# Output projection by Strassen's seven products, with the residual moved into the gate stage

**Trace summary.** One profiled execution on the slowest core, in us unless ns is written; L12 is line 12 of the kernel. 1 busy time (PEld: TensorE's weight loads), 2 busy tenths in 40 slices (PEclk: granted clock), 3 DMA queues, 4 the chain that ended last, 5 costly groups with the idle time before them and its releaser, 6 DMA issues.

```text
span 880.5 us, 10883 instructions
## 1 busy us (share of the span) xinstructions
PE 844.2 (96%) x4177; PEld 710.9 (81%) x4177; DVE 296.9 (34%) x365; ACT 134.0 (15%) x179; POOL 136.9 (16%) x75
## 2 busy tenths in 40 slices
PE   5982999999999999999999999999999989999998
PEld 4851888888888999888888888888888778888886
DVE  3753332333321479303030303030305932222221
ACT  3421010100010234201120112010102210000000
POOL 4430332233222000000000000000000312222221
PEclk9995899999999999999999999999999999999999
DMA  8735763445447983002020212111115434444441
GB/s 255 194 132 158 201 168 90 127 125 139 120 120 176 228 202 70 23 26 72 25 71 29 67 36 59 42 53 46 50 59 174 139 131 144 147 148 148 146 149 50
DMA packets 74439, 99.96 MB, mean 114 GB/s; under 512 B 8280, under 2 KB 55816, under 8 KB 74408
## 3 DMA queue, kind: packets, MB, share of 16 engines
q1 hardware_dynamic: 73232, 98.70, 39.7%
q10 hardware_dynamic: 1032, 0.63, 0.2%
q0 software_dynamic: 144, 0.21, 0.1%
HBM read 63.45 MB, written 36.06 MB: 113 GB/s over the span
## 4 chain that ended last, share of the span: by engine, by line
PE 91%; DVE 4%; DMA 2%; SPq 1%; issue 1%; ACT 0%; DVEq 0%; ACTq 0%
PE ps L1123 90%; DVE w_t L984 1%; SPq L357 1%; DMA lora_b_scratch<-lb_c_lo 1%; DVE w_lo L1005 1%; DMA raw<-in_L_ffn_w 0%; DVE z L891 0%; DMA lb<-lora_b_scratch 0%; DVE h_lo L1075 0%; DMA lora_b_scratch<-lbs_lo 0%; DVE lb_c_lo L909 0%; DMA gate_t<-in_L_ffn_gate 0%; PE ps L1175 0%; ACT L646 0%; DVE mix L858 0%
## 5 line engine op out<-in xcount | busy, mean ns | idle before, releaser
L1123 PE MATMUL ps<-c_hi,w_hi 128*128 128x512 f32 x512 | 199.3, 389 | 0.0
L1123 PE MATMUL ps<-c_lo,w_hi 128*128 128x512 f32 x512 | 199.2, 389 | 0.0
L1123 PE MATMUL ps<-c_hi,w_lo 128*128 128x512 f32 x512 | 199.2, 389 | 0.0
L607 POOL TENSOR_TENSOR res<-x_in,b_s 128x1024 f32<-128x1024 f32 x16 | 51.6, 3228 | 531.3 <-DMA b_s<-in_L_ffn_b 410.0
L1123 PEld LDWEIGHTS ps<-c_hi,w_hi 128*128 128x128 f32 x512 | 96.1, 188 | 20.0
L1123 PEld LDWEIGHTS ps<-c_lo,w_hi 128*128 128x128 f32 x512 | 96.1, 188 | 20.0
L1123 PEld LDWEIGHTS ps<-c_hi,w_lo 128*128 128x128 f32 x512 | 96.1, 188 | 19.8
L1047 DVE SCALAR_TENSOR_TENSOR h_s<-ps,b_s,silu_s 128x512 f32<-128x512 f32 x32 | 24.0, 750 | 248.8 <-PE ps L1123 248.8
L1123 PE MATMUL ps<-w_hi,h_hi 128*128 128x512 f32 x256 | 100.3, 392 | 3.1 <-DVE w_lo L1005 3.1
L1123 PE MATMUL ps<-w_hi,h_lo 128*128 128x512 f32 x256 | 100.3, 392 | 0.0
L1123 PE MATMUL ps<-w_lo,h_hi 128*128 128x512 f32 x256 | 100.2, 391 | 0.0
(11 more groups left out here) (125 smaller groups left out, 740.2 us busy)
## 6 DMA issues: line engine op xcount, KB each, us to landing
raw<-in_L_ffn_w SPq DMA_DIRECT2D x96, 128.0 KB, 3.2
x_scratch<-x_t SPq DMA_DIRECT2D x16, 516.0 KB, 2.7
x_scratch<-x_t SPq DMA_DIRECT2D x128, 64.5 KB, 2.4
x<-x_scratch SPq DMA_DIRECT2D x32, 258.0 KB, 5.9
x_in<-x_scratch SPq DMA_DIRECT2D x16, 516.0 KB, 5.3
x_in<-in_x SPq DMA_DIRECT2D x16, 512.0 KB, 4.2
h_scratch<-h_s SPq DMA_DIRECT2D x32, 256.0 KB, 2.2
h_in<-h_scratch SPq DMA_DIRECT2D x16, 512.0 KB, 4.6
```

The source lines that it names most:

```text
L607: pool.tensor_tensor(res[s][:, :].rearrange("p (b h q) -> p h q b", h=2, q=4), blocks(x1_in[s]), b3_s[:, :].rearrange("p (b h q) -> p h q ...
L1123: return pe.matmul(o, l, r, start=start, stop=stop)
```

**Starting point.**

- time, median of 3 runs: 882.82 us (881.65 to 883.0)
- profiled execution: its own time, and its span: 882.35 us, 880.5 us
- TensorE busy, span: 844.2 us (96%)
- VectorE / ScalarE / GpSimd busy: 296.9 / 134.0 / 136.9 us
- 660 to 700 us: TensorE, VectorE busy, granted clock: 40.00, 29.54 us, 1.00
- 700 to 720 us: the same: 16.89, 9.88 us, 0.91
- 720 to 860 us: the same, data moved: 140.00, 33.50 us, 1.00, 141 GB/s
- first and last matmul of the output projection: starts at 698.01 us, ends at 877.32 us

**Reference program.**

```python
x = x + ffn0(mix0(x, cond, ...), ...)          # first layer
c = conv1(x, cond, ...)                         # second layer, grouped convolution
x12 = jnp.einsum('bsk,mk->bsm', c, w12) + b12   # gate stage
x1, x2 = jnp.split(x12, 2, axis=-1)
x4 = silu(x1) * x2                              # h in the kernel
out = x + jnp.einsum('bsm,nm->bsn', x4, w3) + b3   # output projection and residual
```

**Patch.** Two tiles (256 rows) of h become one unit, seen as a 2 x 2 block matrix A, with 512 inner features on each side; w3 turned is a 2 x 2 block matrix B of 512 x 512 blocks. The output is made from seven block products instead of eight, each 4 x 3 matmuls of 128x512. VectorE makes four sums of blocks of h for each unit (S1 to S4) and, once, four sums of blocks of w3 (T1 to T4). Three banks hold the products of a unit; a bank keeps accumulating after VectorE has added its partial value to the residual, and `w` and `x` are added to several output blocks. The residual x1 + b3 is now made by VectorE in gate steps 0 to 3 into a new scratch tensor, and loaded from there; GpSimd has no part in the output stage. All of w3 is turned in gate steps 6 and 7. Inner feature numbering changes in w12, b12 and w3. The product of `n = 1` (w) ends before `n = 2` (x again) begins.

```diff
-            w12_v = w12.rearrange("(h m b j) l -> h j b m l", h=2, m=4, b=32, j=NJ)
+            w12_v = w12.rearrange("(h m j b) l -> h j b m l", h=2, m=4, j=NJ, b=32)
...
+            store_h(NJ - 1, 0)
+            store_h(NJ - 1, 1)
             sp.wait_ge(h_stored[0], 16 * NJ)
+            sp.wait_ge(w3_sum_made, 4)
             load_h(0, 0)
-            load_x1(0, 0)
+            store_h(NJ - 1, 2)
+            sp.wait_ge(r_stored, 16 * TILES)
+            sp.wait_ge(g2_mm, 4 * NJ + 4)
+            load_res(0, 0)
+            store_h(NJ - 1, 3)
             load_h(1, 1)
+            load_res(1, 1)
...
+            def rows_of_out(u, s, last=False):
+                store_tile(u, s, 0, u * 7 + 6)
+                store_tile(u, s, 1, u * 7 + 7)
+                if not last:
+                    sp.wait_ge(o_mm, u * 7 + 7)
+                    load_h(u + 2, s)
+                    sp.wait_ge(out_stored[s], (u - s) * 16 + 32)
+                    load_res(u + 2, s)
...
-                act.dma_start(b12_s[:, :, :], b12.rearrange("(h p j) -> p h j", h=2, j=NJ)).then_inc(b12_in, 16)
+                for m in range(4):
+                    for h in range(2):
+                        act.dma_start(b12_s[32 * m:32 * m + 32, h, :],
+                                      b12.rearrange("(h m j b) -> h m b j", h=2, m=4, j=NJ)[h, m]).then_inc(b12_in, 16)
...
+            def h_sums(u, s):
+                a11, a12 = h_f[s][:, 0:QH, 0, :], h_f[s][:, QH:, 0, :]
+                a21, a22 = h_f[s][:, 0:QH, 1, :], h_f[s][:, QH:, 1, :]
+                s1, s2, s3, s4 = [hs_f[s][:, n] for n in range(4)]
+                dve.tensor_tensor(s1, a21, a22, ALU.add).then_inc(hs_made, 1)
+                dve.tensor_tensor(s3, a11, a21, ALU.subtract).then_inc(hs_made, 1)
+                dve.wait_ge(hs_made, u * 4 + 1)
+                dve.tensor_tensor(s2, s1, a11, ALU.subtract).then_inc(hs_made, 1)
+                dve.wait_ge(hs_made, u * 4 + 3)
+                dve.tensor_tensor(s4, a12, s2, ALU.subtract).then_inc(hs_made, 1)
...
+            ADDS = (("x", 0, 0), ("w", 0, 0), ("x", 0, 1), ("y", 1, 1), ("x", 1, 1), ("y", 0, 1), ("x", 1, 0))
+            PARTIAL = {1: 0, 4: 3, 5: 2}
+            def add(u, s, n, loaded=None):
+                b, a, half = ADDS[n]
+                if n == 0:
+                    dve.wait_ge(res_loaded[s], loaded)
+                if n in PARTIAL:
+                    dve.wait_ge(out_made, u * 7 + PARTIAL[n] + 1)
+                dve.wait_ge(o_mm, u * 7 + n + 1)
+                cols = res[s][:, a, half * HALF:(half + 1) * HALF]
+                dve.tensor_tensor(cols, bank(OUT_BANK[b] + s), cols, ALU.add).then_inc(out_made, 1)
...
             hidden(7, 2)
+            dve.wait_ge(g2_mm, 4 * NJ + 3)
+            dve.wait_ge(h_loaded[0], 16)
+            h_sums(0, 0)
+            h_lo_tile0(0, 0)
+            h_lo_tile1(0, 0)
+            w3_lo_part(B22, 5)
+            w3_lo_part(T3, 6)
+            h_lo_sums(0, 0, 0)
+            h_lo_sums(0, 0, 1)
             hidden(7, 3)
+            w3_lo_part(T4, 7)
+            add(0, 0, 0, 32)
+            add(0, 0, 1)
+            def rest_of_unit(u, s, loaded):
+                dve.wait_ge(h_loaded[1 - s], loaded)
+                h_sums(u + 1, 1 - s)
+                add(u, s, 2)
+                h_lo_tile0(u + 1, 1 - s)
+                add(u, s, 3)
+                h_lo_tile1(u + 1, 1 - s)
+                add(u, s, 4)
+                h_lo_sums(u + 1, 1 - s, 0)
+                add(u, s, 5)
+                h_lo_sums(u + 1, 1 - s, 1)
+                add(u, s, 6)
...
+            def out_product(o, left, right, first):
+                for k in range(QH):
+                    (l_hi, l_lo), (r_hi, r_lo) = left(k), (right[1][:, k, :], right[2][:, k, :])
+                    for n, (l, r) in enumerate(((l_hi, r_hi), (l_hi, r_lo), (l_lo, r_hi))):
+                        last = pe.matmul(o, l, r, start=first and k == 0 and n == 0, stop=k == QH - 1 and n == 2,
+                                         skip_group_check=True)
+                last.then_inc(o_mm, 1)
...
+                out_product(x, a11, B11, True)
+                w3_ready(2)
+                out_product(w, a12, B21, True)
+                pe.wait_ge(h_lo_made, u * 4 + 3)
+                w3_ready(4)
+                pe.wait_ge(out_made, u * 7 + 1)
+                out_product(x, s2, T2, False)
+                out_product(y, s1, T1, True)
+                pe.wait_ge(h_lo_made, u * 4 + 4)
+                w3_ready(6)
+                pe.wait_ge(out_made, u * 7 + 3)
+                out_product(x, s3, T3, False)
+                pe.wait_ge(out_made, u * 7 + 4)
+                out_product(y, s4, B22, False)
+                w3_ready(7)
+                pe.wait_ge(out_made, u * 7 + 5)
+                out_product(x, a22, T4, False)
...
-            pe.wait_ge(h_made, 4 + 4 * (NJ - 1) + 2)
+            pe.wait_ge(h_made, 4 + 4 * NJ)
```

More of the change, by code:

```diff
@@ L165, in layered_kernel, with w3_slot @@
-        x1_in = [at(f"x1_in{s}", [P, 2, HB + 1], 72 + 4.0625 * s) for s in range(2)]
-        res = [at(f"res{s}", [P, NL], 16 + 4 * s) for s in range(2)]
-        b3_s = at("b3_s", [P, NL], 24)
+        x1_in = at("x1_in", [P, 2, HB + 1], 182.25)
+        r_t = at("r_t", [P, NL], 186.3125)
+        b3_s = at("b3_s", [P, NL], 190.3125)
+        QH = KT // 2
+        UNITS = TILES // 2
+        w3_n1 = at("w3_n1", [P, NJ, HALF], 182.25)
+        w3_n2 = at("w3_n2", [P, NJ, HALF], 166.25)
+        def w3_slot(name, lo_kb, hi_kb, whole=None):
+            return (at(f"{name}_f", [P, QH, HALF], lo_kb)[:, :, :] if whole is None else whole,
+                    at(f"{name}_hi", [P, QH, HALF], hi_kb, F32R), at(f"{name}_lo", [P, QH, HALF], lo_kb, F32R))
@@ new lines, in layered_kernel @@
+        B11 = w3_slot("w3_b11", 182.25, 64, w3_n1[:, 0:QH, :])
+        B21 = w3_slot("w3_b21", 190.25, 72, w3_n1[:, QH:, :])
+        B12 = w3_n2[:, 0:QH, :]
+        B22 = w3_slot("w3_b22", 174.25, 96, w3_n2[:, QH:, :])
+        T1, T2 = w3_slot("w3_t1", 0, 80), w3_slot("w3_t2", 8, 88)
+        T3, T4 = w3_slot("w3_t3", 16, 32), w3_slot("w3_t4", 24, 40)
+        h_f = [at(f"h_f{s}", [P, NJ, 2, P], (166.25, 112)[s]) for s in range(2)]
+        h_lo = [at(f"h_lo{s}", [P, NJ, 2, P], (166.25, 112)[s], F32R) for s in range(2)]
@@ new lines, in layered_kernel @@
+        hs_f = [at(f"hs_f{s}", [P, 4, QH, P], (104, 120)[s]) for s in range(2)]
+        hs_lo = [at(f"hs_lo{s}", [P, 4, QH, P], (104, 120)[s], F32R) for s in range(2)]
+        h_hi0 = [at(f"h_hi0{s}", [P, NJ, P], (199.75, 136)[s], F32R) for s in range(2)]
+        h_hi1 = [at(f"h_hi1{s}", [P, QH, P], (203.75, 140)[s], F32R) for s in range(2)]
+        hs_hi = [at(f"hs_hi{s}", [P, 4, QH, P], (152.25, 128)[s], F32R) for s in range(2)]
+        res = [at(f"res{s}", [P, 2, NL], 48 + 8 * s) for s in range(2)]
@@ L238, in layered_kernel @@
         h_loaded = [sem(f"h_loaded{s}") for s in range(2)]
-        x1_loaded = [sem(f"x1_loaded{s}") for s in range(2)]
+        x1_loaded, r_made, r_stored = sem("x1_loaded"), sem("r_made"), sem("r_stored")
+        w3_hi_made, w3_lo_made, w3_sum_made = sem("w3_hi_made"), sem("w3_lo_made"), sem("w3_sum_made")
+        hs_made = sem("hs_made")
         h_hi_made, h_lo_made = sem("h_hi_made"), sem("h_lo_made")
-        res_made = sem("res_made")
+        res_loaded = [sem(f"res_loaded{s}") for s in range(2)]
         o_mm = sem("o_mm")
@@ L474, in store_h, with load_x1, store_r @@
                              h_s[rb][:, :]).then_inc(h_stored[rb], 16)
-            with sp.Fori(0, NJ - 1) as j:
+            def load_x1(t):
+                sp.wait_ge(r_made, t + 1)
+                sp.dma_start(slots(x1_in), x1_dram[ds(t * P, P), :]).then_inc(x1_loaded, 16)
+            def store_r(t):
+                sp.wait_ge(r_made, t + 2)
+                sp.dma_start(r_dram[ds(t * P, P), :], r_t[:, :]).then_inc(r_stored, 16)
+            sp.wait_ge(conv_mm, NB)
+            sp.dma_start(b3_s[:, :], b3.partition_broadcast(P)).then_inc(b3_in, 16)
+            sp.wait_ge(c_taken, NB + 8)
+            with sp.Fori(0, 4) as j:
+                load_w12(j + 1)
+                for rb in range(RB):
+                    load_x1(j * 4 + rb)
+                    store_h(j, rb)
+                    store_r(j * 4 + rb)
+            with sp.Fori(4, NJ - 2) as j:
                 load_w12(j + 1)
@@ L490, in _, with load_h, load_res @@
             load_w3(2)
             load_w3(3)
-            sp.wait_ge(g2_mm, 4 * NJ + 1)
+            store_h(NJ - 2, 2)
+            store_h(NJ - 2, 3)
+            for c in range(4, 8):
+                load_w3(c)
+            def load_h(u, s):
+                sp.dma_start(h_f[s][:, :, :, :].rearrange("p j t r -> p j (t r)"),
+                             h_dram[:, :, ds(u * 2 * P, 2 * P)].rearrange("j p r -> p j r")).then_inc(h_loaded[s], 16)
+            def load_res(u, s):
+                for a in range(2):
```

(184 more changed lines are left out.)

43 lines of the change are left out of this document (13 added, 30 removed).

**After the run.** Change in run time: -2.3%.

The changed kernel takes 862.82 us (median of 4 runs, 859.09 to 863.9) where the kernel before takes 882.91 us (4 runs, 881.65 to 883.38): a ratio of 0.9768, 95% interval 0.9742 to 0.9795, or 20.1 us less. The profiled execution is the fastest of them, 859.09 us with a span of 857.3 us.

The account below looks back on a forecast made before the run. TensorE was taken to bound the output stage. Terms of -21.8 (matmuls), -3.1 (old stall), +3 (bubble) and +7 us (waits for h) summed to -14.9 us, giving 868 us, range 859 to 877.

Parts of the forecast that it names:

- The bound: Output stage: TensorE bounds it with matmuls following one another; 96 fewer at 0.227 us remove 21.8 us.
- The old wait of 3.1 us for w3's low part: Ahead of the output matmuls: this TensorE stall of 3.1 us goes, as w3 is turned earlier.
- The direction and range: Whole kernel: 868 us, range 859 to 877; faster by over 0.2% 0.91, within 0.2% 0.04, slower 0.05.
- 7 us of waits for h: Output units: h lands at 8.5 us, needed by about 7.5 us; stall near 1 us in each of 7 units.
- The slower side: Output units: h lands at 12 us or later, stalls 3.5 us or more, clock loss some 1.5 us each; 886 us.
- The wait at the start: Start of the output stage: TensorE waits for hidden(7, 3), behind VectorE's sums and low parts; a bubble of 3 us.
- The reduced clock: Behind the bubble at the output stage's start: near 2 us of reduced clock, as after the stall before.
- Ahead of the stage: Gate stage: the residual there has slack, and the eight small b12 loads fall in ScalarE's idle time.

**Why the prediction was right, and which of its terms was not.**

**The main cause.** The output projection does 672 matmuls of 128x512 in place of 768. At 0.2267 us each that is 21.8 us, and the measured gain is 20.1 us (882.91 to 862.82 us, ratio 0.9768, interval 0.9742 to 0.9795). With an eighth product put back into every unit, and all else as changed, the kernel took 883.71 us, the time of the kernel before (ratio 1.0009, interval 0.9996 to 1.0022). The product that Strassen's scheme saves is the gain; the rest of the change only makes room for it.

**The bound: right.** The prediction said that TensorE bounds the output stage and that 96 matmuls at 0.227 us go. In the kernel with the eighth product put back, the other seven take 19.04 us in the chain of waits, 84 x 0.2267 us, and the eighth 2.72 us. The old wait of 3.1 us for w3's low part is gone, as predicted.

**The direction and range: right, the centre too high.** Forecast was 868 us, with 859 to 877 us; measured 862.82 us. The sum was -21.8 (matmuls), -3.1 (the old wait for w3's low part), +3 (a new wait at the start), +7 (waits for h): -14.9 us, where -20.1 us were measured.

**The step that missed: 7 us of waits for h.** VectorE makes the sums of the next unit ahead of the add that releases the fifth product of this one, so a late h stalls TensorE. The prediction took the load of h, 1 MB behind a 0.5 MB store, to land 8.5 us into a unit, against a limit near 7.5 us. The limit was right: the one unit whose sums started 7.9 us in made TensorE wait (0.4 us), and those with a start up to 7.5 us in have no listed wait. The landing was mis-sized: the sums start 7.2 to 7.5 us into the other units, so all units together lose about 0.5 us and not 7 us. The term was worked out from loads and stores of the old kernel of 0.5 MB that landed in 3.2 to 5.3 us, which put 7.3 us between issue and landing; the new load moves twice the bytes in rows of twice the length and lands in 5.9 us by the median. With h loaded ahead of the store the sums start at 6.1 us, and the time does not change (862.28 us). With h loaded behind the residual the sums start some 5 us later, the units wait 28.2 us in all and the kernel takes 903.9 us. So the order of loads as it is stands right at its edge: h earlier is worth nothing, and of 5 us later 4.7 us a unit are lost.

**The slower side: named rightly, priced too low.** The prediction's strongest way to a slower kernel was h landing at 12 us or later, with 3.5 us of wait and 1.5 us of reduced clock in each unit, and it put this at 886 us. Seven times both, on top of the other terms, is 896 us; 886 us is the sum without the clock. With h landing that late the measured kernel took 903.9 us, with 4.7 us of wait and 2.3 us of reduced clock in each of six units.

**The wait at the start: right in kind, 3.6 us and not 3 us.** TensorE waits for the step on VectorE that makes the last block of h. Ahead of it VectorE has sums and low parts, 11 us of them (688.4 to 699.4 us), and starts the step 2.8 us after the last gate matmul has ended (696.64 us). The kind of wait is as predicted. Its size was not worked out: the 12 us of VectorE against 10.9 us of matmuls that the prediction gave differ by 1.1 us, so that 3 us came near is in part luck. Of the 11 us, 4.4 us are low parts of w3; whether they could stand elsewhere was not tried. With the output stage let start one block of h earlier, TensorE waits only 2.9 us in two pieces, and the kernel takes 860.5 us, a ratio of 0.975 to the kernel before (interval 0.9732 to 0.9767), which overlaps that of the changed kernel run again (0.977, 0.975 to 0.9791).

**The reduced clock: expected, but left out of the sum.** The prediction expected some 2 us of it behind the new wait, and its sum took it to be the same as before. Before, it cost 1.7 us behind a wait of 3.1 us (the matmuls from 708.07 to 711.05 us are 0.427 us apart). In the new kernel it cost 3.0 us in one trace and nothing in the other, behind waits of the same 3.6 us, so its share in the 20.1 us differs from run to run.

**Ahead of the stage: right.** The residual on VectorE in the gate stage, the w3 blocks turned during the gate and the eight small b12 loads cost nothing that shows ahead of the stage: an output matmul could start at 698.01 us before, and at 696.48 and 698.71 us in two traces of the changed kernel. From 350 to 650 us TensorE is busy for all 300 us before and after, while VectorE went from 67 to 105 us there.

**What to carry to other kernels.**

Where an engine does the same work at its full rate for a whole stage, and the others have half of their time idle, an algorithm with fewer products can pay by its count, as here 21.8 us of matmuls gave 20.1 us: work out the price of one product from the chain of waits, and then look for the engine order that could give it back. The limit is set by the order on the helping engine: put down for each step when it must start, and place the load that feeds the first of them ahead of the rest; here h was due 7.5 us into a 19 us unit and came at 7.4 us. To learn whether the gain comes from the count or from the new staging, put the saved work back as a repeat that is thrown away: one experiment tells the two apart.

**What the runs showed of the hardware that I had not expected.**

- The same wait of TensorE is not always followed by the reduced clock. After 3.59 us of idle time the matmuls went on 0.227 us apart; in another execution, after 3.63 us, they were 0.427 us apart for 5.7 us. This makes 3 us between executions of one kernel. In six traces with a wait of 3.5 to 3.9 us at this place (the changed kernel twice and four variants of it) the loss behind it was nothing once, 1.7 and 1.8 us, and about 3 us three times. Waits of at most 1.5 us were followed by no such stretch in the one trace that has them at this place.
- Waits of about 5 us inside the stage cost half as much again. In the kernel that loads h last, six waits of 4.0 to 5.1 us sum to 28.2 us, and the matmuls behind them take 13.9 us more than at the full clock.
- A load of 1 MB (5.9 us) took little longer than one of 0.5 MB in the kernel before (4.6 us). Whether the longer rows do this was not isolated. Behind the loads of the residual the same load took 7.5 us.
- An addition on GpSimd holds up an overlapping VectorE subtraction nearly for its whole remainder: 2.69 us in place of 1.22 us. VectorE's adds that read PSUM kept their 0.69 us in the same kernel (56 of them).
